# Zero-padded tails in layer 2's down projections, and the product with the counts on VectorE in place of a mask matmul

## The diff under test

- `wd_sb` gets one full slot of 128 rows for each expert's tail, 9 in place of 5, zero outside the expert's own 48 rows; all chunks of the second mixture now have 128 rows, and each down projection reads 128 rows of both chunks.
- `hid` has 8 buffers instead of 10.
- The transposed scores of the second attention start without the mask matmul. The pass for the maxima keeps its mask.
- The product with the counts moves from GpSimd to VectorE, at the same place in the list of events. It limits the exponential to 3e38 first, so that an infinite one times a count of 0 gives 0.
- The write of `maskT` no longer waits for the scores of the batch before.
- One more memset at the start.

```diff
-NEG = -1e30
+NEG, BIG = -1e30, 3e38
 NPS = 6
-NHID = 10
+NHID = 8
...
-        wg_sb, wu_sb, wd_sb = (sb(n, [P, NE + NT1, P]) for n in ("wg_sb", "wu_sb", "wd_sb"))
+        wg_sb, wu_sb, wd_sb = (sb(n, [P, NE + k, P]) for n, k in (("wg_sb", NT1), ("wu_sb", NT1), ("wd_sb", NE)))
...
             l, e, j = CH[u]
             if l == 0:
                 return min(P, I0 - j * P)
-            return P if e < NE else (SLOT + TAIL if 2 * (e - NE) + 1 < NE else TAIL)
+            return P
...
-            o = SLOT * (e % 2)
-            tail = NE + e // 2
-            return [(len(chunk0) + chunk1.index((1, e, 0)), 0, P, e), (len(chunk0) + chunk1.index((1, tail, 0)), o, o + TAIL, tail)]
+            return [(len(chunk0) + chunk1.index((1, k, 0)), 0, P, at) for k, at in ((e, e), (NE + e // 2, NE + e))]
...
                 own = [quarter[k] for k in place["s1", b, p]]
-                for hh in range(2):
-                    pe.matmul(own[hh], identb[:, :], maskT[:, :, :].rearrange("p c q -> p (c q)"), start=True, stop=False)
                 for c in range(KC1):
                     for hh in range(2):
                         o = SLOT * hh
                         m = pe.matmul(own[hh][:, c * NQ:(c + 1) * NQ], k1st[o:o + SLOT, p, c * P:(c + 1) * P], qp1[o:o + SLOT, p % 2, :],
-                                      start=False, stop=(c == KC1 - 1))
+                                      start=True, stop=True)
...
+            dve.memset(wd_sb[:, NE:2 * NE, :], 0.0).then_inc(pre_dve, 1)
...
                     dve.wait_ge(u_read, rel["cnt", b, NCNT - 1] + 1)
-                    if b >= 1:
-                        dve.wait_ge(f_psum, fill["s1", b - 1, NP - 1] + 1)
...
+                elif kind == "mu":
+                    k = (2 * n) % 4
+                    dve.wait_ge(f_read, fill["s1", b, n] + 1)
+                    dve.scalar_tensor_tensor(out=probs1[:, k:k + 2, :], in0=probs1[:, k:k + 2, :], scalar=BIG,
+                                             in1=cntT[b % 2].rearrange("p c q -> p (c q)").unsqueeze(1).to_broadcast([P, 2, 512]),
+                                             op0=ALU.min, op1=ALU.mult).then_inc(mulp, 1)
...
-                elif kind == "mu":
-                    k = (2 * n) % 4
-                    pool.wait_ge(f_read, fill["s1", b, n] + 1)
-                    pool.tensor_tensor(probs1[:, k:k + 2, :], probs1[:, k:k + 2, :],
-                                       cntT[b % 2].rearrange("p c q -> p (c q)").unsqueeze(1).to_broadcast([P, 2, 512]), ALU.mult).then_inc(mulp, 1)
```

More of the change, by code:

```diff
@@ L433, in load_late @@
             def load_late():
-                sp.wait_ge(pre_dve, 10)
+                sp.wait_ge(pre_dve, 11)
                 for dst, a, s in ((wg_sb, wg, swg), (wu_sb, wu, swu)):
@@ L444, in load_late @@
                 for h in range(2):
-                    sp.dma_start(wd_sb[SLOT * h:SLOT * h + TAIL, NE:NE + 4, :],
+                    sp.dma_start(wd_sb[SLOT * h:SLOT * h + TAIL, NE:NE + 8, :].rearrange("p (k h) d -> p k h d", h=2)[:, :, h, :],
                                  wd.rearrange("(k h) i d -> h i k d", h=2)[h, P:I1, :, :]).then_inc(w3_in, 16)
-                sp.dma_start(wd_sb[0:TAIL, NE + 4, :], swd[P:I1, :]).then_inc(w3_in, 16)
+                sp.dma_start(wd_sb[0:TAIL, 2 * NE - 1, :], swd[P:I1, :]).then_inc(w3_in, 16)
             nkey = 0
@@ L830, in _ @@
             act.wait_ge(w2_in, 16 * 8)
-            act.wait_ge(pre_dve, 10)
+            act.wait_ge(pre_dve, 11)
             for ev in EV:
@@ L1005, in _ @@
             dve.tensor_tensor(bo_bc[:, :], quarter[1][:, 0:D], bo_bc[:, :], ALU.add).then_inc(pre_bo, 1)
-            dve.wait_ge(pre_dve, 10)
+            dve.wait_ge(pre_dve, 11)
             st.wait()
@@ L1186, in _ @@
                                            pattern=[[-1, V1]], channel_multiplier=1))
-            pool.wait_ge(pre_dve, 10)
+            pool.wait_ge(pre_dve, 11)
             pool.wait_ge(stage_psum, len(stages))
```

## What the kernel has to compute

```python
# second attention: softmax over the 64 listed keys (a key may be listed more than once)
c_sel = c_kv[jnp.arange(b)[:, None, None], indices]
kv = (c_sel @ W_kv_up.T).reshape(b, nq, K, 2, H, HD)
scores = jnp.einsum('bqhd,bqkhd->bqkh', q, k) * SCALE
attn = jax.nn.softmax(scores, axis=2)
out = jnp.einsum('bqkh,bqkhd->bqhd', attn, v).reshape(b, nq, d)
...
# second mixture
g = jnp.einsum('th,ehi->eti', x, w_gate)
u = jnp.einsum('th,ehi->eti', x, w_up)
eo = jnp.einsum('eti,eih->eth', jax.nn.silu(g) * u, w_down)
out = jnp.einsum('te,eth->th', combine, eo)
```

## Baseline

| | |
|---|---|
| median of the runs | 1853.64 us |
| the profiled execution: its time, its span | 1856.58 us, 1854.6 us |
| busy: TensorE, its weight loads, VectorE, ScalarE, GpSimd | 85%, 47%, 59%, 43%, 40% |
| chain that ended last, by engine | TensorE 63%, VectorE 10%, GpSimd 10%, ScalarE 5% |
| chain, by line | 671 12%, 660 9%, 604 8%, 661 7%, 1236 3% |
| mean granted clock of TensorE | 0.92 of full |
| line 1127, VectorE, 1024 f32 values per partition | 64 times, mean 1224 ns |
| line 1022, VectorE, idle before it | 228.4 us, 220.9 us of it for the matmuls of line 576 |
| line 892, ScalarE, exponential of 1024 values | 64 times, mean 1024 ns |

### Profiler output for the unedited kernel

The page is one execution under the profiler, slowest core; times in us unless marked ns, Lnnn a source line. Parts: engine busy times, 40 slices in busy tenths (PEclk is TensorE's granted clock), DMA queues, the critical chain, the costliest instruction groups (busy, mean ns, idle before and its releaser), DMA issues.

```text
span 1854.6 us, 34408 instructions
## 1 busy us (share of the span) xinstructions
PE 1582.5 (85%) x12939; PEld 869.8 (47%) x13006; DVE 1103.3 (59%) x2509; ACT 805.9 (43%) x1214; POOL 738.4 (40%) x1145
## 2 busy tenths in 40 slices
PE   3289798889988898889998898889988798899667
PEld 3133363346633574336633574345733465347425
DVE  3276476546766576556766476655766477655323
ACT  2146426651366425671366524661266524672211
POOL 0336305741178214771168313771058412750140
PEclk8589799988999999999999999997999999999757
DMA  6310300022000300012000200012000200000000
GB/s 196 64 39 28 89 1 1 27 48 46 1 10 19 67 26 1 18 38 50 15 10 20 67 26 1 18 34 44 26 1 28 56 15 1 2 14 4 1 0 3
DMA packets 64853, 53.65 MB, mean 29 GB/s; under 512 B 14762, under 2 KB 57140, under 8 KB 64692
## 3 DMA queue, kind: packets, MB, share of 16 engines
q1 hardware_dynamic: 64692, 51.47, 11.4%
HBM read 38.98 MB, written 12.46 MB: 28 GB/s over the span
## 4 chain that ended last, share of the span: by engine, by line
PE 63%; DVE 10%; POOL 10%; ACT 5%; issue 5%; SPq 4%; DMA 3%; POOLq 0%; ACTq 0%; DVEq 0%
PE um L671 12%; PE um L660 9%; PE ob L604 8%; PE um L661 7%; PE um L576 5%; DVE mx L1022 4%; PE um L591 4%; POOL big L1236 3%; PE um L554 3%; DMA kst<-k_parts 2%; DVE mx L1127 2%; ACT probs L846 2%; PE um L645 2%; SPq L498 1%; PE um L712 1%
## 5 line engine op out<-in xcount | busy, mean ns | idle before, releaser
L1022 DVE TENSOR_REDUCE mx<-um 128x2 f32<-128x802 f32 (+1 forms) x512 | 504.9, 991 | 228.4 <-PE um L576 220.9
L846 ACT ACTIVATE probs<-um 128x1024 f32<-128x1024 f32 (+1 forms) x448 | 426.6, 963 | 228.0 <-PE um L591 221.6
L852 ACT ACTIVATE hid<-um 128x256 f32<-128x256 f32 (+3 forms) x328 | 125.5, 383 | 503.7 <-PE um L661 503.6
L604 PE MATMUL ob<-probs,vaug 128*9 128x256 f32 (+1 forms) x3328 | 286.9, 394 | 12.4 <-ACT oT L822 12.2
L1201 POOL TENSOR_TENSOR big<-iotab,idx_lo 128x512 bf16<-128x512 bf16 x256 | 266.0, 1055 | 14.7 <-PE um L748 9.5
L576 PE MATMUL um<-kst,qa 64*128 64x401 bf16 (+1 forms) x1024 | 184.2, 359 | 63.6 <-DMA kst<-k_parts 38.1
L1164 POOL CAST qst<-nm 128x4 bf16<-128x4 f32 x64 | 17.1, 268 | 470.9 <-DVE nm L1028 470.4
L591 PE MATMUL um<-big,kst 64*128 64x256 bf16 (+1 forms) x1664 | 173.0, 281 | 16.5 <-ACT big L892 4.6
L1040 DVE SCALAR_TENSOR_TENSOR x<-um,cw,x 128x128 f32<-128x128 f32 x288 | 87.7, 346 | 126.2 <-PE um L671 126.2
L1034 DVE TENSOR_TENSOR hid<-hid,um 128x256 f32<-128x256 f32 (+3 forms) x328 | 133.5, 412 | 24.2 <-ACT hid L852 22.8
L576 PEld LDWEIGHTS um<-kst,qa 64*128 64x128 bf16 x1024 | 50.1, 95 | 202.3 <-issue 65.8
(11 more groups left out here) (209 smaller groups left out, 2265.1 us busy)
## 6 DMA issues: line engine op xcount, KB each, us to landing
kst<-k_parts SPq DMA_DIRECT2D x384, 50.0 KB
k_parts<-big SPq DMA_DIRECT2D x72, 128.0 KB, 1.9
ctx_sb<-in_ctx SPq DMA_DIRECT2D x8, 768.0 KB
k1st<-k_parts SPq DMA_DIRECT2D x96, 32.0 KB
k_parts<-big SPq DMA_DIRECT2D x24, 64.0 KB, 1.6
kst<-in_L_ffn_w SPq DMA_DIRECT2D x1, 1408.0 KB
x<-in_x SPq DMA_DIRECT2D x8, 128.0 KB, 2.2
out<-x SPq DMA_DIRECT2D x8, 128.0 KB, 1.9
```

The costliest lines, as they stand in the source:

```text
L604: m = pe.matmul(ob[q:q + V1, 0:NQ], vaug[b % 2][0:kn, c, 2 * p + hh, :], probs[0:kn, (2 * (NGB * b + g) + hh) % NPS, (c % 2) * NQ:(c % 2 + ...
L846: act.activation(probs[0:kn, k:k + 2, 0:w], own_banks, ACT.Exp).then_inc(f_read, 1)
L852: act.activation(hid[0:nr, own % NHID, :], quarter[place[ev][0]][0:nr, 0:NQ], ACT.Silu).then_inc(th_ready, 1)
L1022: dve.tensor_reduce(mx[:, p % 2, s, :, j], pair[:, :, 0:w], AX, ALU.max, negate=True).then_inc(u_read, 1)
```

## Measured

Change in run time: -4.3%.

The changed kernel takes 1779.72 us (median of 4 runs, 1769.98 to 1783.99) against 1856.59 us before on the same chip: a ratio of 0.9573, 95% interval 0.9519 to 0.9627, 76.9 us less. The profiled execution took 1783.99 us, with a span of 1782.0 us and a mean granted clock of 0.916. Measured again, beside a kernel before of 1852.3 us, the ratio was 0.9553 (0.9468 to 0.9638). Every ratio compares executions in the chip's fast state alone, so it can differ a little from that of the two medians; with the product back on GpSimd one of the four executions, of 1811.6 us, was a slow one and its ratio leaves it out.

The account below looks back on a forecast made before the run. The prediction took TensorE to bound the kernel in both changed stages (busy 85% of the span, 63% of the chain). Its sum was 1853.6 - 40 - 25 - 20 + 12 = 1780.6, say 1781 us, range 1748 to 1814.

Parts of the forecast that it names:

- The three parts of the gain: Layer 2 down projections 40 us, second attention's mask matmuls 25 us, product moved to VectorE 20 us back less 12 us.
- the down projections: Layer 2, line 671: padded tails avoid changes between short row tile and full array; 51 us, counted as 40.
- the mask matmuls: Second attention's scores: 0.54 us for each of 64 pairs, 35 us, counted as 25 since ScalarE and VectorE are also awaited.
- the part I took off: Layer 2 down projections: 51 us cut to 40, as VectorE's products and maxima would make it nearly as full.
- The price: Layer 2 down projections: 88 ns for each of 576 matmuls, from 209 ns against 121 ns in layer 1.
- The product on VectorE: Second attention: 20 us back of TensorE's 28 us wait for GpSimd; 12 us charged for later maxima and waits for banks.
- The product's price of 1.15 us: Product on VectorE, priced from its maximum reading 1024 values per partition in 1.22 us; 64 times gives 74 us more work.
- The prediction's case for a slower kernel: Product holds VectorE 138 us over 64 pairs, TensorE paying nearly all: about 1880 us; chance of slower by over 0.5%: 0.04.
- Two hid buffers fewer: Down projections: each chunk's still comes well before its hid buffer's reuse, so no cost.

## Review

### Why the prediction was right, and where it was off

The forecast was 1781 us with a range of 1748 to 1814; the kernel takes 1779.7 us. The three parts of the gain were each named with their mechanism. That the total is nearly exact is luck, as two misses cancel: the down projections gave more than was counted, the mask matmuls less.

**The main cause: the tails' row tiles.** The padding of the down projections gives 56 of the 77 us: with it alone (and the two hid buffers fewer) the kernel took 1802.2 us against 1858.4 (ratio 0.9686, interval 0.9657 to 0.9716). The prediction put the slow layer 2 down projections down to changes between a short row tile and the full array. This is now shown, as the time of a down projection follows the number of changes and not the number of short matmuls. With the same 48-row matmuls merely reordered, so that a down projection has two such changes in place of four, its time fell from 1.67 to 1.28 us and the kernel's by 33.5 us (28 us of which are 72 times 0.39 us; the rest stays open). With no change, all rows padded, it is 0.88 us. About 0.20 us for each change, 0.79 us for a down projection, 72 times is 57 us. The Trainium skill, "TensorEngine Tiling (Array Packing)", section "Tiling Modes", Key Properties, states that changing the tiling mode drains TensorE. The three times agree, if a piece of 48 rows runs in another mode than one of 128; no row of the profile names the mode.

**What failed there: the part I took off.** The prediction had 51 us for this and counted only 40, as VectorE would become nearly as full. It did not: in a second mixture's stretch of 36.2 us VectorE was busy for 24.2 us, and with the padding alone TensorE's waits for the maxima did not grow (25.9 us before, 25.3 after, summed over its rows). The price was also a little low, since it set the spacing of 209 ns per matmul in layer 2 against one of 121 ns in layer 1, and these rows aren't alike. In both layers the kernel before has down projections of two lengths about 0.1 us apart: 1.67 and 1.77 us in layer 2, 1.33 and 1.44 us in layer 1. The prediction compared a short one of layer 2 with a long one of layer 1. This is a short one of layer 1, in the timeline of weight loads of the kernel before:

```profile
673.99 1.41 PEld L671 LDWEIGHTS um<-w2T,hid 128*128 128x128 f32 x12 [0.18 <-issue]
675.33 0.28 PEld L660 LDWEIGHTS um<-xnT,w1T 128*96 128x96 f32 x2
```

Its 12 matmuls take 1.34 us, 112 ns each, much as layer 2 padded with 0.88 us for 8, 110 ns each. So the pieces of 96 rows in layer 1 cost nothing that can be seen, and a short one of layer 2 less a short one of layer 1 gives about 97 ns for each of 576 matmuls, 56 us. The term is 56, not 40.

**The mask matmuls.** The transposed scores of the second attention now start without the matmul that adds the mask. The prediction had 0.54 us for each of 64 pairs, 35 us, and counted 25. With the mask put back into the changed kernel it took 1791.1 us (ratio 0.9632), 11 us more by the ratios, whose intervals overlap. In stretches of the second attention in which the clock was 1.00, seven pairs of heads took 69.5 us with the mask and 67.5 without: 0.29 us a pair, 18 us in all. So about half of the TensorE time that goes is really gained; the rest seems to be met by other waits: TensorE's for ScalarE's exponentials (lines 589, 574 and 615 of the changed kernel, with the copies) summed to 21.9 us with the mask and 26.9 us without, and its wait for the reload of the key parts by DMA, once in each batch, to 37.1 us and 43.8 us. These are single profiles, and the second profile of the changed kernel had 38.7 us of that DMA wait, so I count only the 18 us at full clock as shown, and leave open how much of it each run gets. Without the mask and with the product still on GpSimd the kernel took 1801.5 us, much as with the padding alone: its clock was lower (0.899 to 0.916 against 0.922 to 0.926). In the one batch where both ran at clock 1.00, seven pairs took 61.1 us with the product on GpSimd and 61.7 us in the changed kernel.

**The product on VectorE.** The exponentials times the counts are now formed on VectorE, not on GpSimd. Forecast: 20 us back from TensorE's wait for GpSimd, 12 us lost to later maxima, 8 in all. Measured, by comparing the padding alone with the padding and the move: ratios 0.9686 and 0.9632, 10 us; the intervals just overlap, and seven pairs at clock 1.00 (70.6 and 69.5 us) give 10 us too. Both halves of the mechanism can be seen: TensorE's wait for the product fell from 27.9 to 9.2 us, and its waits for the maxima rose from 25.3 to 37.8 us, 12.5 us against the 12 that were charged. The product's price of 1.15 us was too low: the mean is 1.48 us. The shortest takes 1.21 us. Of the 64, 36 take at most 1.23 us, and none of them runs beside a subtraction of line 1202 on GpSimd; 25 take 1.59 to 2.15 us, and all of these do. First the summary of line 1124 for one of the two buffers of counts (shortest, median and longest in ns), then a stretch of the timeline:

```profile
L1124 DVE SCALAR_TENSOR_TENSOR big<-big,cntT x32: 1208/1262/2143, 310.1 to 1592.5; 128x1024 f32<-128x1024 f32 x32
...
549.22 3.02 POOL L1202 TENSOR_TENSOR big<-iotab,idx_lo 128x512 bf16<-128x512 bf16 x2
549.75 1.60 DVE L1124 SCALAR_TENSOR_TENSOR big<-big,sq_nat 128x1024 f32<-128x1024 f32 x1
```

The two GpSimd instructions, which take 1.04 us each as a rule, took 3.02 us together here. The Trainium skill, "GPSIMD Engine Reference", section "Specifications", says that GpSimd's SBUF interfaces are shared with VectorE, with contention for VectorE instructions with two SBUF inputs; the product has two, and this row agrees.

**Why it was not slower.** The prediction's case for a slower kernel let each product hold VectorE for the exponential and itself, 138 us, and TensorE pay nearly all. VectorE did wait 36.2 us in all for exponentials and spent 94.6 us on products, but it had room: its waits for TensorE's scores in front of the first attention's maxima fell from 220.9 to 173.7 us, and ahead of the second attention's from 65.0 to 19.4. TensorE paid 12.5 us.

**The smaller steps.** Two hid buffers fewer: part of the padding alone, whose gain is all that the row tiles explain, so no cost shows; it wasn't tried by itself. The sum: 40, 25 and 8 us forecast for padding, masks and product; 56, 11 and 10 us measured. The padding and the two changes of the second attention add up: the latter without the padding gave 0.9847, and 0.9847 times 0.9686 is 0.9538, against 0.9573 and 0.9553 measured for the whole.

### What to carry to other kernels

When matmuls that use few rows alternate with full ones, look at the spacing of their loads, not at their rows: here four changes cost 0.79 us in a 0.88 us job, and zero rows that make all pieces alike take that back, while an order that puts like pieces side by side took back half of it. A producer can be moved onto a busier engine if that engine's own time is mostly waits; charge the waits of what stands behind it in its queue, which were 12.5 us here. Here a saving on the bottleneck needed no discount for a neighbour that was 67% busy. Matmuls removed from a stage in which other waits stand close behind do need one: here half was kept.

### What was not expected of the hardware

- A kernel with fewer matmuls ran at a lower clock. With the mask matmuls gone and the product still on GpSimd, each of the four executions had a mean granted clock of 0.899 to 0.916 (the kernel before: 0.917 to 0.927). In the profiled one the clock was 0.86 to 0.93 over the second attention in each of the first six batches; one fall went to 0.64 in 10 us, after 20 us in which TensorE was busy for 8.01 and 7.63 us of 10. In the changed kernel one of these six batches had such a fall, in the kernel before two. By this count the falls go with the masks gone and the product on GpSimd, both together; what sets one off isn't shown, as stretches with 7.75 and 7.95 us of 10 busy kept their clock of 1.00. The kernel took 1801.5 us, about the time of the padding alone (ratios 0.9655 and 0.9686). So the removal of the masks showed a gain only together with the move; the interval of 0.9557 to 0.9753 leaves room for some gain without it.
- VectorE's product and GpSimd's subtraction slow each other when they overlap: 1.21 us became up to 2.15, and in the stretch shown two subtractions of 1.04 us took 3.02 us together.
